# The head of an attention and mixture-of-experts kernel on one core: its first PE work and the order of its first products

## The chip, the cores and the metric

The kernel runs on one core of one Trainium2 chip. Its time is that of one execution on the device in microseconds: before the change the median of three runs is 1431.06 us (1430.62 to 1432.37). A core has TensorE (PE; its weight loads are shown as PEld), VectorE (DVE), ScalarE (ACT), GpSimd (POOL), the queue engine SyncE (SP) and 16 DMA engines.

## What is computed

The reference, cut to what matters here (N = 2048 rows, D = 512):

```python
xn = layernorm(x)                       # (2048, 512)
q = xn @ W_q.T + b_q ; k = xn @ W_k.T + b_k ; v = xn @ W_v.T + b_v
z = (q @ k.T) / sqrt(512) * adj ; z = where(z == 0, -10000, z)
x = x + relu(softmax(z, axis=1) @ v)
x = x + ffn(layernorm(x))               # a shared expert and 8 routed ones, top 2
```

All is float32. The kernel never forms q and k. It computes the product A = W_q.T W_k once and the scores from xn A xn.T. The biases then come in as a row c2 = b_k W_q (a term for each query), a vector c1 = W_k.T b_q (a term for each key channel, held with one value in each partition) and the scalar bb = b_q . b_k.

## The kernel before, in words

A float32 operand that is to be multiplied fast is split in two halves of the type fp32r: "h" is the operand copied by ACT, "l" is the operand less "h", by DVE (`minus`). `product` makes three matmuls from each pair of chunks (h by h, h by l, l by h), each 128 x 512 (PASSES, `product`, line 234). DC = 4 is the number of chunks of 128 in D, NT = 16 the number of row tiles of 128.

Each engine has one program written out by hand, and they wait for each other by named semaphores. `wait(engine, name, value)` issues a wait only where the value is above zero. The head, before the steady part, is this. SP loads the biases, the four chunks of W_q, the four of W_k, two tiles of x, W_v, and more of x. POOL writes constants and ends with the mask `before`; DVE and PE wait for that. DVE fills `bk_rep` (b_k along the free axis, 128 equal columns). PE then forms c2 in bank 6 by four plain float32 matmuls (L596), c1 and bb by 20 float32 matmuls with 2 columns (L604), the product A one output chunk at a time (`A_chunk(c)`, 12 matmuls into bank 4 + c), turns W_v by 16 transposes (L636), turns the first two tiles of normalised x (`turn_input`, L620) and starts the loop over row tiles, `values(t)`. For each row tile that loop has 4 transposes and 12 matmuls on PE; on DVE the statistics of x three tiles ahead (`measure`), its normalisation two ahead (`layer_norm`, L1197), and the low halves xnT_l and v_l; on POOL the power -1/2 (`power`) and xn times c2 (`bias_terms`, L508); on ACT its sum along the row (`bias_sum`) and the copies of the high halves. After it come the attention rows and then the experts.

Of the kernel before, what the change touches and what calls it, by code (L numbers as in the profile page):

```python
# [5 lines left out]
F32 = mybir.dt.float32  # L6
# [7 lines left out]
P = 128  # L14
# [4 lines left out]
def gnn_moe(nc, x, adj, w_q, b_q, w_k, b_k, w_v, b_v, w_r, wg_s, wu_s, wd_s, wg, wu, wd, out):  # L19
# [38 lines left out]
    with ExitStack() as ctx:  # L58
# [34 lines left out]
        x_late = at("x_late", 120 * K, [P, 2, D])  # L93
        c2_rep = at("c2_rep", 194 * K, [P, D])
# [4 lines left out]
        bk_rep = at("bk_rep", 192 * K, [P, DC, P])  # L99
# [46 lines left out]
        bqk = keep("bqk", [P, 2, DC])  # L146
        c1 = keep("c1", [P, DC])
        bb = keep("bb", [P, 1])
# [147 lines left out]
        CONSTS = 8  # L296
# [6 lines left out]
        def _(sp):  # L303
# [21 lines left out]
            wait(sp, "wv_turned", DC)  # L325
# [10 lines left out]
            def store(i):  # L336

                wait(sp, "x1_done", i + 1)
                sp.dma_start(rows(acc, i), x1[:]).then_inc(sem("x1_out"), 16)
                wait(sp, "x2T_done", i + 1)  # L340
# [39 lines left out]
            wait(sp, "y_ps", NT)  # L380
            wait(sp, "x2t_out", 16 * 4)
# [4 lines left out]
            wait(sp, "scores", 4 * NT)  # L386
# [11 lines left out]
            wait(sp, "sent", 64 * NT)  # L398
# [7 lines left out]
            wait(sp, "table", 1)  # L406
            wait(sp, "pad_row", 1)
# [17 lines left out]
            for b in range(1, E + 1):  # L425
                wait(sp, "gate", FC * b + 1)
# [7 lines left out]
                if b == 1:  # L434
                    wait(sp, "tail_turned", 1)
                    load_tail(2)
                first = sp.value_load(table[0:1, TAIL_FROM + b - 1:TAIL_FROM + b], min_val=1, max_val=TAILS - 1)
                end = sp.value_load(table[0:1, TAIL_FROM + b:TAIL_FROM + b + 1], min_val=2, max_val=TAILS - 1)
                with sp.Fori(first, end) as t:
                    wait(sp, "tail_turned", t + 1)  # L440
                    load_tail(t + 2)

            b = FIRST_SHARED
            wait(sp, "gate", FC * b + 1)
# [20 lines left out]
            for n in range(BLOCKS - FIRST_SHARED):
                wait(sp, f"out{n}", 64)
# [3 lines left out]
        def _(pool):  # L470
            pool.memset(ident[:], 0.0).then_inc(sem("pz"), 1)
            pool.memset(before[:], 1.0).then_inc(sem("pz"), 1)
            pool.memset(ones[:], 1.0).then_inc(sem("consts"), 1)
            pool.memset(neg_half[:], -0.5).then_inc(sem("consts"), 1)
            pool.iota(base[:], pattern=[[REGION, E]], base=0, channel_multiplier=0,
                      allow_small_or_imprecise_dtypes=True).then_inc(sem("consts"), 1)
            pool.iota(region[:], pattern=[[REGION, E]], base=0, channel_multiplier=0,
                      allow_small_or_imprecise_dtypes=True).then_inc(sem("consts"), 1)
            pool.iota(iota8[:], pattern=[[1, E]], base=0, channel_multiplier=0,
                      allow_small_or_imprecise_dtypes=True).then_inc(sem("consts"), 1)  # L480
            pool.iota(tail_no[:], pattern=[[1, TAILS]], base=1, channel_multiplier=0,
                      allow_small_or_imprecise_dtypes=True).then_inc(sem("consts"), 1)
# [1186 lines left out]
```

## Time and profile before

| | |
|---|---|
| median of 3 runs | 1431.06 us |
| profiled execution, its own time | 1431.42 us |
| its span | 1429.3 us |
| PE busy | 1417.1 us (99%), 7140 matmul records |
| DVE busy | 672.1 us (47%) |
| ACT busy | 438.1 us (31%) |
| POOL busy | 188.9 us (13%) |
| chain that ended last | PE 98%, DVE 1% |

The span runs from the first to the last recorded instruction, and 2.1 us of the execution's time lie around it. A plain float32 matmul shows as two records. A busy PE is one with a matmul in its pipe, whatever its clock. PEclk in a view is the granted clock of PE, 1.00 for 2.4 GHz and 0.50 for 1.2 GHz.

### The profile page before, as it was taken

Reading aid. Unit: us, or ns where it says so; the run is one execution under the profiler, and the core shown is the slowest. Engines: PE = TensorE matmul, PEld = TensorE weight load, DVE = VectorE, ACT = ScalarE, POOL = GpSimd, SP = SyncE. Lnnn points to the kernel's source line nnn. Section 1 sums busy time; section 2 is a strip of 40 time slices with the busy share of each in tenths; the row PEclk is TensorE's granted clock in tenths of the full one; section 3 lists DMA queues with packets and bytes.
Section 4 is the critical chain, followed back from the end, with each engine's and each line's share of the span. In section 5 each row is a group of like instructions: output and inputs, shape, how many; then the busy total and the mean of one; then the engine's idle time right before and its main releaser. Section 6 shows DMA issues by size and latency. Waiting matters only on the chain.

```text
span 1429.3 us, 19916 instructions
## 1 busy us (share of the span) xinstructions
PE 1417.1 (99%) x7140; PEld 1224.3 (86%) x7140; DVE 672.1 (47%) x1425; ACT 438.1 (31%) x705; POOL 188.9 (13%) x233
## 2 busy tenths in 40 slices
PE   8999999999999999999999999999999999999999
PEld 6788888888888888898999889898898989888887
DVE  4955656665666577543253425234152525242222
ACT  3521121222111235343243424234242525231211
POOL 1510111121112133011001010101101010100000
PEclk9999999999999999999999999999999999999999
DMA  4811222232213256272617134251435262621000
GB/s 145 247 58 65 99 72 73 73 99 85 81 66 118 73 178 235 89 213 54 197 31 214 29 74 156 44 200 34 117 109 151 78 160 86 183 88 60 0 30 30
DMA packets 81666, 149.81 MB, mean 105 GB/s; under 512 B 10464, under 2 KB 20704, under 8 KB 79536
## 3 DMA queue, kind: packets, MB, share of 16 engines
q1 hardware_dynamic: 65312, 117.76, 23.9%
q0 software_dynamic: 9760, 18.93, 6.7%
q10 hardware_dynamic: 6528, 12.22, 3.1%
q8 instruction: 43, 0.70, 0.2%
q14 instruction: 23, 0.19, 0.0%
HBM read 109.90 MB, written 40.04 MB: 105 GB/s over the span
## 4 chain that ended last, share of the span: by engine, by line
PE 98%; DVE 1%; DMA 0%; SPq 0%; issue 0%; POOL 0%; ACT 0%; DVEq 0%; POOLq 0%
PE bank L234 92%; PE bank L667 2%; PE bank L690 1%; PE bank L871 1%; PE bank L820 1%; PE bank L684 0%; DMA wk_raw<-in_L_gnn_W_k_dram 0%; PE bank L827 0%; PE bank L620 0%; PE bank L604 0%; SPq L312 0%; DVE y L1546 0%; PE bank L698 0%; PE bank L636 0%; DVE xn L1197 0%
## 5 line engine op out<-in xcount | busy, mean ns | idle before, releaser
L1514 DVE TENSOR_TENSOR hid<-bank,hid 128x384 f32<-128x384 f32 (+1 forms) x96 | 57.8, 602 | 355.6 <-PE bank L234 355.6
L234 PE MATMUL bank<-dn_h,hT_h 128*128 128x512 f32 x416 | 167.1, 402 | 0.3 <-DVE hT_l L1185 0.3
L234 PE MATMUL bank<-dn_h,hT_l 128*128 128x512 f32 x416 | 163.2, 392 | 0.0
L234 PE MATMUL bank<-dn_l,hT_h 128*128 128x512 f32 x416 | 162.8, 391 | 0.0
L234 PE MATMUL bank<-xq_h,gate_h 128*128 128x384 f32 (+1 forms) x384 | 136.2, 355 | 0.1
L234 PE MATMUL bank<-xq_h,gate_l 128*128 128x384 f32 (+1 forms) x384 | 136.1, 354 | 0.0
L234 PE MATMUL bank<-xq_l,gate_h 128*128 128x384 f32 (+1 forms) x384 | 135.7, 353 | 0.0
L234 PE MATMUL bank<-xq_h,up_h 128*128 128x384 f32 (+1 forms) x384 | 135.6, 353 | 0.0
L234 PE MATMUL bank<-xq_h,up_l 128*128 128x384 f32 (+1 forms) x384 | 135.4, 353 | 0.0
L234 PE MATMUL bank<-xq_l,up_h 128*128 128x384 f32 (+1 forms) x384 | 135.3, 352 | 0.0
L1089 ACT ACTIVATE hid<-bank 128x384 f32<-128x384 f32 (+1 forms) x96 | 50.7, 528 | 224.0 <-PE bank L234 224.0
L912 ACT ACTIVATE hT_h<-hid 128x384 fp32r<-128x384 f32 (+1 forms) x96 | 54.0, 563 | 180.8 <-DVE hid L1514 158.8
L234 PE MATMUL bank<-xnT_h,yT_h 128*128 128x512 f32 x256 | 103.8, 406 | 0.0
L234 PE MATMUL bank<-v_h,pT_h 128*128 128x512 f32 x256 | 103.7, 405 | 0.0
L234 PE MATMUL bank<-v_h,pT_l 128*128 128x512 f32 x256 | 100.3, 392 | 0.0
L234 PE MATMUL bank<-xnT_h,yT_l 128*128 128x512 f32 x256 | 100.1, 391 | 0.0
L234 PE MATMUL bank<-v_l,pT_h 128*128 128x512 f32 x256 | 100.0, 391 | 0.0
L234 PE MATMUL bank<-xnT_l,yT_h 128*128 128x512 f32 x256 | 100.0, 391 | 0.0
L234 PEld LDWEIGHTS bank<-dn_h,hT_l 128*128 128x128 f32 x416 | 78.0, 188 | 17.0
L234 PEld LDWEIGHTS bank<-dn_h,hT_h 128*128 128x128 f32 x416 | 78.2, 188 | 16.3 <-issue 2.1
L234 PEld LDWEIGHTS bank<-dn_l,hT_h 128*128 128x128 f32 x416 | 78.3, 188 | 13.8
L560 POOL DMA_INDIRECT acc<-y,q_owner x24 | 37.6, 1568 | 355.0 <-ACT y L912 300.6
(214 smaller groups left out, 2791.1 us busy)
## 6 DMA issues: line engine op xcount, KB each, us to landing
adj_t<-in_adj_dram SPq DMA_DIRECT2D x16, 1024.0 KB
gate_raw<-in_L_ffn_Wg_dram SPq DMA_DIRECT2D x16, 1024.0 KB, 5.4
up_raw<-in_L_ffn_Wu_dram SPq DMA_DIRECT2D x16, 1024.0 KB, 9.1
dn_raw<-in_L_ffn_Wd_dram SPq DMA_DIRECT2D x16, 1024.0 KB, 11.3
x_t<-in_x_dram SPq DMA_DIRECT2D x24, 256.0 KB, 4.3
slots<-x2row ACTq DMA_DIRECT2D x12, 512.0 KB, 4.3
e_x<-slots ACTq DMA_DIRECT2D x22, 256.0 KB, 2.7
acc<-x SPq DMA_DIRECT2D x16, 256.0 KB
```

What stands on the lines that cost most here:

```text
L234: mm = pe.matmul(o, lhs(a, c), rhs(b, c), start=first and n == 1, stop=last and n == 3 * len(chunks))
L560: pool.indirect_dma_start(acc, bass.IndirectOffsetOnAxis(ap=at_, axis=0), y[b % 2][:, k, :], None, compute_op=ALU.add).then_inc(sem("added ...
L667: mm = pe.transpose(bank[4 + g % 2][:, c * P:(c + 1) * P], sc[:, b, k * P:(k + 1) * P], ident[:])
L690: mm = pe.matmul(bank[7][:, 0:E], x2T[:, c, :], w_r_sb[:, c, :], start=c == 0, stop=c == DC - 1)
L820: mm = pe.transpose(bank[to][:, c * P:(c + 1) * P], e_x[:, q % 2, c * P:(c + 1) * P], ident[:])
L871: mm = pe.transpose(bank[5 + f][:, c * P:(c + 1) * P], hid[:, f, c * P:(c + 1) * P], ident[:])
L912: return act.activation(o, i, ACT.Copy) if scale is None else act.activation(o, i, ACT.Copy, scale=scale)
L1089: act.activation(hid[:, c % 2, 0:w], bank[c % 2][:, 0:w], ACT.Silu).then_inc(sem("silu"), 1)
L1514: dve.tensor_tensor(hid[:, c % 2, 0:w], bank[2 + c % 2][:, 0:w], hid[:, c % 2, 0:w], ALU.mult).then_inc(sem("hid"), 1)
```

## The change

Only the head changes. All other lines of the diff write a wait whose value is above zero as `engine.wait_ge(sem(name), value)`, which issues the same instruction; behind the head the engines' instructions are those of before.

- SP loads the chunks of W_q and W_k in turn (q0, k0, q1, k1, ...), and ACT and DVE split them in that order.
- POOL first writes a tile `idle` of zeros (128 x 512). PE runs 14 matmuls (WARM) of it by itself into bank 3, which nothing reads. The semaphores of the constants become one, `setup`, with numbered steps.
- b_k and b_q are both spread to 128 columns and split in halves on DVE (`replicated`, 8 instructions each). c2 becomes three fp32r matmuls for each chunk of W_q (`c2_part`), 12 in all, in bank 2. c1 becomes a full row of 512 columns, equal in all partitions, by 12 fp32r matmuls behind A (`c1_row`, bank 4), of which DVE takes the diagonal of each block of 128 by four multiply-and-sum instructions with the identity. The scalar bb is summed from the product of the biases, by one DVE instruction and one matmul with one column.
- A is summed by chunks of the contracted axis: `A_part(o)` makes 12 matmuls, three into each of banks 4 to 7, and only the last part ends all four. W_v is turned in two halves around `A_part(3)`.
- DVE does the two first `measure` and `layer_norm` ahead of c2's copy, and the copies before_r and ones_r between them. On ACT the copies of A come behind those of W_v.

```diff
@@ SP
-            for raw, w, name in ((wq_raw, w_q, "wq"), (wk_raw, w_k, "wk")):
-                for c in range(DC):
+            for c in range(DC):
+                for raw, w, name in ((wq_raw, w_q, "wq"), (wk_raw, w_k, "wk")):
                     sp.dma_start(raw[:, c, :], w.rearrange("(p c) n -> p c n", c=DC)[:, c, :]).then_inc(sem(f"in_{name}{c}"), 16)
@@ POOL
+            pool.memset(idle[:], 0.0).then_inc(sem("setup"), 1)
...
@@ PE
-            pe.wait_ge(sem("consts"), CONSTS)
-            ...
+            pe.wait_ge(sem("setup"), SETUP["idle"])
+            for n in range(WARM):
+                pe.matmul(bank[3][:], idle[:, 0:P].bitcast(F32R), idle[:].bitcast(F32R), start=True, stop=True)
+            pe.wait_ge(sem("setup"), SETUP["triangle"])
+            def c2_part(o):
+                pe.wait_ge(sem("bias_parts"), DC + o + 1)
+                pe.wait_ge(sem("wq_l"), o + 1)
+                mm = product(pe, bank[2][:], lambda a, o: bk[a][:, o, :], lambda b, o: wq[b][:, o, :], range(o, o + 1),
+                             first=o == 0, last=o == DC - 1)
+                if o == DC - 1:
+                    mm.then_inc(sem("c2_ps"), 1)
+            def A_part(o):
+                pe.wait_ge(sem("wq_l"), o + 1)
+                pe.wait_ge(sem("wk_l"), o + 1)
+                for c in range(DC):
                     mm = product(pe, bank[4 + c][:], lambda a, o: wq[a][:, o, c * P:(c + 1) * P],
                                  lambda b, o: wk[b][:, o, :], range(o, o + 1), first=o == 0, last=o == DC - 1)
-                mm.then_inc(sem("A_ps"), 1)
+                    if o == DC - 1:
+                        mm.then_inc(sem("A_ps"), 1)
+            def c1_row():
+                pe.wait_ge(sem("bias_parts"), 4 * DC)
+                product(pe, bank[4][:], lambda a, o: bq[a][:, o, :], lambda b, o: wk[b][:, o, :], range(DC))
+                pe.wait_ge(sem("dot_parts"), 1)
+                pe.wait_ge(sem("triangle"), 2)
+                pe.wait_ge(sem("A_done"), 2)
+                pe.matmul(bank[5][:, 0:1], ones_r[:].bitcast(F32), bqk_sum[:], start=True, stop=True).then_inc(sem("biases"), 1)
@@ DVE
+            def replicated(o, n, done):
+                for c in range(DC):
+                    dve.tensor_scalar(o["h"][:, c, :], ones[:], bqk[:, n, c:c + 1], None, ALU.mult).then_inc(sem("bias_parts"), 1)
+                for c in range(DC):
+                    dve.wait_ge(sem("bias_parts"), done + c + 1)
+                    dve.scalar_tensor_tensor(out=o["l"][:, c, :], in0=ones[:], scalar=bqk[:, n, c:c + 1],
+                                             in1=o["h"][:, c, :].bitcast(F32), op0=ALU.mult, op1=ALU.subtract
+                                             ).then_inc(sem("bias_parts"), 1)
-            dve.tensor_copy(c1[:], bank[7][:, 0:2 * DC].rearrange("p (c a) -> p c a", a=2)[:, :, 0]).then_inc(sem("c1_done"), 1)
...
             dve.wait_ge(sem("biases"), 1)
+            for c in range(DC):
+                dve.tensor_tensor_reduce(out=diag[:], in0=bank[4][:, c * P:(c + 1) * P], in1=ident[:], scale=1.0, scalar=0.0,
+                                         op0=ALU.mult, op1=ALU.add, accum_out=c1[:, c:c + 1]).then_inc(sem("c1_done"), 1)
+                dve.wait_ge(sem("c1_done"), c + 1)
```

PE's first instructions before (the names are the tiles, and a number behind one tells its copies apart):

```order
L596 MATMUL bank6<-wq_raw_70,bk_rep_85 128x512 [waits in_wq0,bk_rep,consts]
L596 MATMUL bank6<-wq_raw_70,bk_rep_85 128x512 [waits in_wq1]
L596 MATMUL bank6<-wq_raw_70,bk_rep_85 128x512 [waits in_wq2]
L596 MATMUL bank6<-wq_raw_70,bk_rep_85 128x512 [waits in_wq3]
L604 MATMUL bank7<-bqk_137,wk_raw_69 128x2 [waits in_wk2,in_wk1,in_wk3,in_wk0,in_b]
L604 MATMUL bank7<-bqk_137,wk_raw_69 128x2 x15
L604 MATMUL bank7<-bqk_137,bk_rep_85 128x2 x4
L234 MATMUL bank4<-wk_h_74,wq_h_72 128x512 [waits wk_l,wq_l]
L234 MATMUL bank4<-wk_l_75,wq_h_72 128x512
...
L234 MATMUL bank4<-wk_h_74,wq_h_72 128x512 [waits wk_l]
```

And now:

```order
L605 MATMUL bank3<-idle_90 128x512 [waits setup]
L605 MATMUL bank3<-idle_90 128x512 x13
L240 MATMUL bank2<-wq_h_72,bk_h_86 128x512 [waits wq_l,bias_parts,setup]
L240 MATMUL bank2<-wq_l_73,bk_h_86 128x512
L240 MATMUL bank2<-wq_h_72,bk_l_87 128x512
L240 MATMUL bank4<-wk_h_74,wq_h_72 128x512 [waits wk_l,wq_l]
L240 MATMUL bank4<-wk_l_75,wq_h_72 128x512
L240 MATMUL bank4<-wk_h_74,wq_l_73 128x512
L240 MATMUL bank5<-wk_h_74,wq_h_72 128x512
...
L240 MATMUL bank2<-wq_h_72,bk_h_86 128x512 [waits wq_l,bias_parts]
...
L240 MATMUL bank4<-wk_h_74,wq_h_72 128x512 [waits wk_l,wq_l]
```

The float32 matmuls with 512 and with 2 columns have gone; before, A filled bank 4 first. Now the zeros stand first, three matmuls of c2 lead each part of A, and each part goes on from bank to bank.

PE's end of the head before, up to `values(0)` in bank 2:

```order
L234 MATMUL bank7<-wk_h_74,wq_h_72 128x512 [waits wk_l]
...
L234 MATMUL bank7<-wk_h_74,wq_l_73 128x512
L620 MATMUL bank1<-ident_133,xn_78 128x128 [waits ln1_done,wvT_l]
L620 MATMUL bank1<-ident_133,xn_78 128x128 x3
L234 MATMUL bank2<-wvT_h_76,xnT_h_49 128x512 [waits xnT_l]
```

And now, where x's first tile is turned, the rest of W_v, the row c1 and bb follow:

```order
L240 MATMUL bank7<-wk_h_74,wq_l_73 128x512
L651 MATMUL bank0<-ident_138,xn_78 128x128 [waits ln1_done,wvT_l]
L651 MATMUL bank0<-ident_138,xn_78 128x128 x3
L643 MATMUL bank2<-ident_138,wv_raw_71 128x128 [waits c2_done]
L643 MATMUL bank2<-ident_138,wv_raw_71 128x128 x3
L643 MATMUL bank3<-ident_138,wv_raw_71 128x128 x4
L240 MATMUL bank4<-wk_h_74,bq_h_88 128x512 [waits bias_parts,A_done]
...
L638 MATMUL bank5<-bqk_sum_143,ones_r_140 128x1 [waits A_done,triangle,dot_parts]
L651 MATMUL bank1<-ident_138,xn_78 128x128 [waits ln1_done]
...
L240 MATMUL bank2<-wvT_h_76,xnT_h_49 128x512 [waits xnT_l,wvT_l]
```

The row c1 stands between the rest of W_v and the second turned tile, and bb waits for A's second chunk.

DVE before, from A's third chunk to the second layer norm ahead of the loop's steady pace:

```order
L1185 TENSOR_TENSOR A_l<-bank,A_h 128x512 [waits A_h]
L1185 TENSOR_TENSOR xnT_l<-bank,xnT_h 128x4x128 [waits xnT_h]
L1185 TENSOR_TENSOR A_l<-bank,A_h 128x512 [waits A_h]
L1185 TENSOR_TENSOR xnT_l<-bank,xnT_h 128x4x128 [waits xnT_h]
L1197 TENSOR_SCALAR xn<-x_late,mv,rstd 128x512 [waits rstd,sq_terms,xn_turned]
L1189 BN_STATS stat<-x_late 128x6 [waits x_in3]
```

And now, between A's chunks and the same layer norm:

```order
L1222 TENSOR_TENSOR A_l<-bank,A_h 128x512 [waits A_h] x3
L1313 ISA diag,c_144<-bank,ident 128x128 [waits biases]
L1313 ISA c_144 128x1
L1313 ISA diag,c_144<-bank,ident 128x128 [waits c1_done]
...
L1313 ISA diag,c_144<-bank,ident 128x128 [waits c1_done]
L1313 ISA c_144 128x1
L1316 COPY bb<-bank 128x1 [waits c1_done]
L1222 TENSOR_TENSOR xnT_l<-bank,xnT_h 128x4x128 [waits xnT_h]
L1234 TENSOR_SCALAR xn<-x_late,mv,rstd 128x512 [waits rstd,sq_terms,xn_turned]
L1226 BN_STATS stat<-x_late 128x6 [waits x_in3]
```

Each diagonal is two rows (multiply and sum, and the read of the sum) with a wait ahead of the next; they stand ahead of xnT_l and the layer norm of tile 2.

## Rows read from the trace of the kernel before

**Rows 1.** waits of PE: engine, line, waited for, total, times, longest.
```profile
PE bank L596 <- DMA wq_raw<-in_L_gnn_W_q_dram: 5.6, 1, 5.6
```

**Rows 2.** windows: stretch, length, busy (instructions) by engine, PEclk, DMA share, GB/s.
```profile
17.30:22.80 5.50, 5.50 (x14) 4.34 (x15) 0.23 (x2) 0.00 (x0) 0.00 (x0) 0.50 0.04 11
40.00:45.00 5.00, 3.37 (x18) 2.61 (x17) 4.86 (x12) 1.80 (x6) 2.99 (x4) 1.00 0.92 238
```

**Rows 3.** timeline of PE: start us, length us, engine, line, operation, names.
```profile
12.30 3.70 PE L604 MATMUL bank<-bqk,wk_raw 128*128 128x2 f32 x32 [1.21 <-DMA wk_raw<-in_L_gnn_W_k_dram]
...
17.34 0.77 PE L234 MATMUL bank<-wk_h,wq_h 128*128 128x512 f32 x1
17.91 0.63 PE L234 MATMUL bank<-wk_l,wq_h 128*128 128x512 f32 x1
18.34 0.63 PE L234 MATMUL bank<-wk_h,wq_l 128*128 128x512 f32 x1
...
25.30 0.40 PE L234 MATMUL bank<-wk_h,wq_l 128*128 128x512 f32 x1
25.53 1.91 PE L636 MATMUL bank<-ident,wv_raw 128*128 128x128 f32 x16
...
33.22 0.60 PE L620 MATMUL bank<-ident,xn 128*128 128x128 f32 x4
33.57 0.48 PE L234 MATMUL bank<-wvT_h,xnT_h 128*128 128x512 f32 x1
...
41.90 0.47 PE L234 MATMUL bank<-wvT_h,xnT_h 128*128 128x512 f32 x1 [1.63 <-DVE v_l L1185]
```

**Rows 4.** timeline of PE's weight loads, 8 to 10.1 us.
```profile
8.26 0.34 PEld L596 LDWEIGHTS bank<-wq_raw,bk_rep 128*128 128x128 f32 x1 [0.52 <-issue]
9.11 0.29 PEld L596 LDWEIGHTS bank<-wq_raw,bk_rep 128*128 128x128 f32 x1 [0.52 <-issue]
9.64 0.19 PEld L596 LDWEIGHTS bank<-wq_raw,bk_rep 128*128 128x128 f32 x1 [0.24 <-issue]
10.07 0.19 PEld L596 LDWEIGHTS bank<-wq_raw,bk_rep 128*128 128x128 f32 x1 [0.24 <-issue]
```

**Rows 5.** timeline of ACT, 5 to 13 us.
```profile
5.45 1.98 ACT L912 ACTIVATE wq_h<-wq_raw 128x512 fp32r<-128x512 f32 x3 [3.20 <-DMA wq_raw<-in_L_gnn_W_q_dram]
7.65 0.63 ACT L912 ACTIVATE wq_h<-wq_raw 128x512 fp32r<-128x512 f32 x1 [0.22 <-DMA wq_raw<-in_L_gnn_W_q_dram]
8.40 0.63 ACT L912 ACTIVATE wk_h<-wk_raw 128x512 fp32r<-128x512 f32 x1
10.40 0.63 ACT L912 ACTIVATE wk_h<-wk_raw 128x512 fp32r<-128x512 f32 x1 [1.37 <-DMA wk_raw<-in_L_gnn_W_k_dram]
11.51 1.31 ACT L912 ACTIVATE wk_h<-wk_raw 128x512 fp32r<-128x512 f32 x2 [0.48 <-DMA wk_raw<-in_L_gnn_W_k_dram]
```

**Rows 6.** timeline of DVE, 14 to 36 us.
```profile
14.06 0.68 DVE L1189 BATCH_NORM_STATS2 stat<-x_t 128x6 f32<-128x512 f32 x1
...
15.07 0.68 DVE L1189 BATCH_NORM_STATS2 stat<-x_t 128x6 f32<-128x512 f32 x1
...
28.01 1.88 DVE L1185 TENSOR_TENSOR wvT_l<-bank,wvT_h 128x512 fp32r<-128x512 f32 x3
...
35.15 0.69 DVE L1185 TENSOR_TENSOR xnT_l<-bank,xnT_h 128x512 fp32r<-128x512 f32 x1 [0.40 <-ACT xnT_h L912]
```

**Rows 7.** timeline of POOL, up to 4 us.
```profile
0.96 0.20 POOL L471 MEMSET ident<- 128x128 f32 x1 [0.29 <-POOLq L1656]
...
3.17 0.52 POOL L493 MEMSET x2row<- 128x512 f32 x1
```

**Rows 8.** groups of DVE by line: form, count, busy us, mean ns.
```profile
L1313 DVE CUSTOM_DVE_ANT_0 sc<-sc,fill 128x512 f32<-128x512 f32 x64 | 44.3, 693 | 9.8 <-DVE fill L1309 6.9 <-issue 2.1
...
L1398 DVE CUSTOM_DVE_ANT_0 rsel<-route,rank 128x8 f32<-128x8 f32 x32 | 5.4, 168 | 4.9 <-DVE route L1398 2.3 <-DVE rank L1396 2.3
L1313 DVE DVE_READ_ACCUMULATOR2_ANT mx<- 128x1 f32 x64 | 5.3, 83 | 0.0
```

More of the change, by code:

```diff
@@ L295, in gnn_moe @@
         RANKED = 13
-        CONSTS = 8
+        WARM = 14
+        SETUP = {name: n + 1 for n, name in enumerate((
+            "idle", "ident_zeros", "before", "ones", "neg_half", "base", "region",
+            "iota8", "tail_no", "tok", "owner_zeros", "owner_fill", "ident", "triangle", "zero"))}
         CLEARS = 12
@@ L434, in _ @@
                 if b == 1:
-                    wait(sp, "tail_turned", 1)
+                    sp.wait_ge(sem("tail_turned"), 1)
                     load_tail(2)
@@ L472, in _ @@
-            pool.memset(before[:], 1.0).then_inc(sem("pz"), 1)
-            pool.memset(ones[:], 1.0).then_inc(sem("consts"), 1)
-            pool.memset(neg_half[:], -0.5).then_inc(sem("consts"), 1)
+            pool.memset(idle[:], 0.0).then_inc(sem("setup"), 1)
+            pool.memset(ident[:], 0.0).then_inc(sem("setup"), 1)
+            pool.memset(before[:], 1.0).then_inc(sem("setup"), 1)
+            pool.memset(ones[:], 1.0).then_inc(sem("setup"), 1)
+            pool.memset(neg_half[:], -0.5).then_inc(sem("setup"), 1)
@@ L590, in _ @@
         def _(pe):
-            pe.wait_ge(sem("consts"), CONSTS)
-            pe.wait_ge(sem("bk_rep"), DC)
-            for o in range(DC):
-                pe.wait_ge(sem(f"in_wq{o}"), 16)
-                mm = pe.matmul(bank[6][:], bk_rep[:, o, :], wq_raw[:, o, :], start=o == 0, stop=o == DC - 1)
-            mm.then_inc(sem("c2_ps"), 1)
-            pe.wait_ge(sem("in_b"), 32)
-            for o in range(DC):
-                pe.wait_ge(sem(f"in_wk{o}"), 16)
-            for c in range(DC + 1):
-                for o in range(DC):
-                    lhs = wk_raw[:, o, c * P:(c + 1) * P] if c < DC else bk_rep[:, o, :]
-                    mm = pe.matmul(bank[7][:, 2 * c:2 * c + 2], lhs, bqk[:, :, o], start=o == 0, stop=o == DC - 1)
@@ L605, in _ @@
-            mm.then_inc(sem("biases"), 1)
-            def A_chunk(c):
-                for o in range(DC):
-                    wait(pe, "wk_l", o + 1)
+            pe.wait_ge(sem("setup"), SETUP["idle"])
[9 more added lines that the diff above has]
+                    mm.then_inc(sem("c2_ps"), 1)
@@ new lines, in c1_row, with turn_values @@
+            def c1_row():
[5 more added lines that the diff above has]
+                pe.matmul(bank[5][:, 0:1], ones_r[:].bitcast(F32), bqk_sum[:], start=True, stop=True).then_inc(sem("biases"), 1)
+            def turn_values(c):
+                for o in range(DC):
+                    mm = pe.transpose(bank[c][:, o * P:(o + 1) * P], wv_raw[:, o, c * P:(c + 1) * P], ident[:])
+                mm.then_inc(sem("wv_turned"), 1)
@@ L623, in values @@
             def values(t):
-                wait(pe, "xnT_l", t + 1)
+                pe.wait_ge(sem("xnT_l"), t + 1)
                 wait(pe, "v_l", t - 1)
@@ L1242, in _ @@
             measure(0)
             measure(1)
+            dve.tensor_copy(before_r[:], before[:]).then_inc(sem("triangle"), 1)
+            layer_norm(0)
+            dve.tensor_copy(ones_r[:], ones[:]).then_inc(sem("triangle"), 1)
+            layer_norm(1)
+            dve.wait_ge(sem("c2_ps"), 1)
+            dve.tensor_copy(c2_rep[:], bank[2][:]).then_inc(sem("c2_done"), 1)
+            values_turned(0)
+            values_turned(1)
+            measure(2)
+            A_chunk(0)
+            inputs(0)
```

261 lines of the change are left out of this document (132 added, 129 removed).

## The prediction

> **What bounds the kernel now.** I read the shares of the page first: PE is busy for 1417.1 of 1429.3 us, and the chain that ended last runs over PE for 98% of the span. So only what makes PE start earlier, wait less or do less counts. The view of PE's waits then shows where its idle time lies: 5.6 us ahead of the first matmul, until the first chunk of W_q lands [rows 1], 1.2 us ahead of the matmuls with 2 columns, and 1.6 us in the third row tile, for DVE's v_l [rows 3]. All of it is in the first 42 us, where the change lies. Behind 42 us PE hardly waits, so what the head saves stays saved.
>
> Next I read PE's clock. In the windows the granted clock is 0.50, that is 1.2 GHz, from 17.3 to 22.8 us [rows 2]. The timeline shows it at work: matmuls of 512 columns begin 0.43 us apart there (17.91, 18.34) and 0.23 us apart later (25.30, 25.53) [rows 3]. What PE did before the fall was to idle for 1.2 us and then run 40 records with 2 columns. The first matmuls are slow too: the weight loads of c2's matmuls begin 0.85 us apart up to 9.11 us and 0.43 us apart from 9.64 us on [rows 4]. PE began at 5.56 us, so it took some 3.8 us of float32 work to come up to 2.4 GHz.
>
> Last I read when the chunks of weights land, off ACT's timeline: it takes the first at 5.45, waits for the fourth until 7.65, has the fifth by 8.40, and waits for the sixth, seventh and eighth until 10.40, 11.51 and some 12.2 us [rows 5]. The product A starts only at 17.34 [rows 3], behind c2, c1 and bb, and `values(0)` at 33.57. That is the stretch to shorten.
>
> **The change, part by part.** Times are from the start of the span.
>
> Zeros. A memset of 128 x 512 on POOL takes 0.52 us, and POOL's first one starts at 0.96 [rows 7], so PE can start at 1.5. With the clock coming up after 3.8 us, as before, 9 of the 14 run at 0.43 and 5 at 0.23: 3.9 + 1.1 = 5.0 us, ending at 6.5. The other end is that the clock doesn't rise among them at all: 14 x 0.43 = 6.0, ending at 7.5. Nothing waits for them before about 6.9 (below). I take the first. POOL's other constants come 0.4 us later, and so does DVE's start; the first split of weights is at 6.1 and covers that.
>
> Splitting. Each chunk costs ACT 0.66 us and DVE 0.60 to 0.69 (three in 1.88) [rows 5, 6]. The order is now q0, k0, q1, k1 and so on, so with the landings above DVE has q0 split at 6.8, k0 at 7.5, q1 at 8.1, k1 at 9.0, q2 at 9.8, k2 at 11.8, q3 at 12.9 and k3 at 13.5.
>
> PE's work up to `values(0)`, at 2.4 GHz. One matmul of 512 columns is 0.228 us, a transpose (1.91 - 0.27) / 15 = 0.11, four of them with what follows 0.35, and a record of the small float32 matmuls 3.70 / 32 = 0.11 [rows 3].
> - c2: 4 x 3 x 0.228 = 2.7
> - A: 48 x 0.228 = 10.9
> - W_v turned: 16 x 0.11 = 1.8; x turned twice: 0.7
> - c1: 12 x 0.228 = 2.7; bb: two records, 0.2
> - three changes from float32 to fp32r at 0.1 each (17.34 to 17.91 and 33.57 begin with such a longer one): 0.3
>
> The sum is 19.4 us. It starts at 6.85, with q0 split. Part o of A starts at 7.5, 11.0, 14.4 and 18.8, in each case behind its chunks' splits (7.5, 9.0, 11.8, 13.5), so PE is no longer bound by the weights after 7.5. All DMA of the head has landed by 17.3, as the DMA share of 0.04 behind it shows [rows 2], and W_v is wanted at 17.9. `values(0)` then starts at 6.85 + 19.4 = 26.25 instead of 33.57: 7.3 us earlier. Of that, 10 us come from starting A at 7.5 instead of 17.34 and 2.7 us from never falling to 1.2 GHz in it (13 matmuls x 0.2), against c2 and c1, which now stand inside the chain.
>
> DVE beside it. After k3 at 13.5 come 8 instructions for b_q (128 x 128). Forms of 8 and 512 elements of the same kind take 0.17 and 0.69 [rows 8], so by the line between them one of 128 is 0.29, and 0.2 to 0.25 from start to start; 1.9 us, until 15.6 with the product of the biases. Two `measure` take 1.0 each [rows 6], then come two normalisations of 0.6 and two small copies: 19.3. The copy of c2 (c2 done on PE at 18.0) and two of W_v's halves end at 21.1. The first turn of x is wanted on PE at 21.5: ready by 0.4 us. Then measure(2), A's first chunk, xnT_l, W_v's two others and A's three others take DVE to 26.3; c1's row and bb are done at about 26.1.
>
> The diagonals. Four times a multiply-and-sum of 128 x 128 and the read of the sum, each waited for: 0.29 + 0.08 [rows 8] + 0.04 for the wait = 0.41; four 1.65 and bb's copy 0.15. By the forms around, one pair costs at least 0.17 + 0.08 and at most 0.69 + 0.08, that is 1.0 to 3.1 us for four. So xnT_l of tile 1 starts at 28.15. PE gets by without it until values(1). But behind it stand the layer norms of tiles 2 and 3, which PE's turns wait for, two measures and v_l. Before, xnT_l of tile 1 started at 35.15 [rows 6] and PE went on, behind v_l of tile 0, at 41.90 [rows 3]: 6.75 us later. All of that chain is DVE and POOL work that doesn't change, so PE can start values(2) at 28.15 + 6.75 = 34.9. By its own work it would be there at 33.1, so the old wait of 1.6 us stays and is some 1.8 to 2.2 us now. DVE still sets this point; it came 7.0 us earlier, not 7.3.
>
> After it PE is the slower of the two again, as before, and nothing else is changed. The saving is 7.0 us. Against the profiled execution: 1431.42 - 7.0 = 1424.4; the median stands 0.36 below that execution, so against it 1424.06. I say 1424.0.
>
> The Trainium skill, "TensorE: Matmul & The Clock Gate", section "What's actually happening", says that what warms PE is time spent busy and not a count of matmuls, and that one kernel showed 6, 11 or 14 cold ones in different runs. This trace agrees with the slow start (3.8 us [rows 4]) and has one case only. By 14 cold ones here, all the zeros would be slow and the forecast 0.6 us later, by 6 cold ones nothing would change, since PE has to wait for q0 in either case.
>
> **The rivals.**
> - A. The zeros don't bring the clock up (their data don't switch, or they stop too early), and it rises only under the real work, 3.8 us behind 6.85. Then 9 matmuls cost 0.2 more: 1.8 us, saving 5.2, 1425.9. For it: no row shows a matmul on zeros. Against it: nothing in the trace hangs on data, the first rise came under matmuls like any.
> - B. DVE is late for the first turn of x. It has only 0.4 us to spare at 21.5 and 16 small instructions that the trace doesn't price. At 0.69 each the 8 for b_q cost 5.5 instead of 1.9; all of DVE behind it, the diagonals too, comes 3.6 us later, saving 3.4: 1427.7. With diagonals at 0.77 as well the saving is 2.0: 1429.1. Against it: small forms were short wherever they stand.
> - C. Nothing to be seen: the head is shorter, but the row tiles are bound by DVE behind it, because x tiles or POOL come no earlier, and the saving is given back in the tiles up to values(15). It would give 1430 to 1431. Against it: the loads of tiles 4 and 5 wait for layer norms that come earlier too, and PE didn't wait in any tile behind the third.
> - D. Slower: the clock falls in the row tiles. PE now idles some 0.5 us ahead of turning tile 2 and about 2 us ahead of values(2), close together. If it then stays at 1.2 GHz, a row tile of 12 matmuls costs 12 x 0.2 = 2.4 us more. One fall like that of 17 to 22.8 us costs 2.7 and leaves a gain; from three tiles on (7.2 us) the change is a loss, and five, with 12 us, would give 1436. Against it: the idle 1.6 us there left the granted clock at 1.00 before [rows 2].
>
> **How the numbers follow.** The forecast has 0.70, A 0.13, B 0.08, C 0.05, D 0.04. For the range: the diagonals at 0.25 a pair and b_q's instructions at the lower price give 1.0 to 1.4 us more of saving, until PE's own work binds at 8.2 or so, hence 1422.7. At the other end diagonals at 0.77 (1.5 less) with A (1.8 less, partly the same time) give 1427.0; B and beyond are left out. Faster or slower by 0.2%, 2.9 us, is about what can be told from no change. The forecast, A and nearly all of B are faster: 0.90. Same: C and the end of B, 0.06. Slower: 0.04.
>
> **What would show it.** In the profile after: 14 matmuls of `idle` from 1.5 us, the later ones 0.23 apart; c2's first at 6.9; A's parts at 7.5, 11.0, 14.4 and 18.8 without a wait; granted clock 1.00 through 17 to 23 us; `values(0)` at 26.3, values(2) at 34.9 behind a wait of about 2 us for v_l. A is right if the matmuls behind 6.9 stand 0.43 apart, B if PE waits ahead of turning x, C if PE waits in the tiles behind the third, D if matmuls there are 0.43 apart. The forecast is wrong if values(2) starts later than 37.

## The result, and the profile after

The changed kernel takes 1423.92 us (median of 5 runs, 1423.89 to 1424.09), the one before, run beside it, 1430.62 us (5 runs, 1428.88 to 1432.37). The ratio is 0.9953, with a 95% interval of 0.9939 to 0.9968: 6.7 us less, where 7.0 were forecast. The interval is 4.6 to 8.7 us on that scale, so a hit within 0.3 us is partly luck. Its width comes from the kernel before: in 17 more runs of it the times went from 1428.71 us, with a mean granted clock of 0.999, to 1433.84 us, with 0.996. The changed kernel shows 1.00 in every run. The two profiled executions take 1424.09 and 1431.42 us, with spans of 1422.4 and 1429.3 us. PE is busy for 1415.2 us of the span (99%).

PE's waits in the kernel after (engine, line, waited for: total, times, longest), which answer to [rows 1]:

```profile
PE bank L240 <- DVE v_l L1222: 1.6, 1, 1.6
PE bank L605 <- POOL idle L481: 1.5, 1, 1.5
PE bank L240 <- DVE hT_l L1222: 0.3, 1, 0.3
PE bank L651 <- DVE xn L1234: 0.3, 1, 0.3
```

The 5.6 us for the first chunk of weights are 1.5 us for the zeros' memset, the 1.2 us ahead of the 2-column matmuls have gone, the wait for v_l in the third row tile is as long as before, and a wait of 0.3 us ahead of turning x's third tile is new.

PE's timeline after (start, length, engine, line, operation, names), which answers to [rows 3]:

```profile
1.54 6.04 PE L605 MATMUL bank<-idle 128*128 128x512 f32 x14 [1.54 <-POOL idle L481]
7.42 0.40 PE L240 MATMUL bank<-wq_h,bk_h 128*128 128x512 f32 x1
7.65 0.39 PE L240 MATMUL bank<-wq_l,bk_h 128*128 128x512 f32 x1
...
8.11 0.39 PE L240 MATMUL bank<-wk_h,wq_h 128*128 128x512 f32 x1
...
18.32 1.03 PE L643 MATMUL bank<-ident,wv_raw 128*128 128x128 f32 x8
19.11 0.48 PE L240 MATMUL bank<-wk_h,wq_h 128*128 128x512 f32 x1
...
21.93 0.60 PE L651 MATMUL bank<-ident,xn 128*128 128x128 f32 x4
22.37 1.04 PE L643 MATMUL bank<-ident,wv_raw 128*128 128x128 f32 x8
23.16 0.48 PE L240 MATMUL bank<-wk_h,bq_h 128*128 128x512 f32 x1
...
26.00 0.28 PE L638 MATMUL bank<-bqk_sum,ones_r 128*128 128x1 f32 x2
26.14 0.63 PE L651 MATMUL bank<-ident,xn 128*128 128x128 f32 x4
26.53 0.48 PE L240 MATMUL bank<-wvT_h,xnT_h 128*128 128x512 f32 x1
...
29.83 0.66 PE L651 MATMUL bank<-ident,xn 128*128 128x128 f32 x4 [0.32 <-DVE xn L1234]
...
35.29 0.47 PE L240 MATMUL bank<-wvT_h,xnT_h 128*128 128x512 f32 x1 [1.61 <-DVE v_l L1222]
```

From 7.42 to `values(0)` at 26.53 no row carries a wait, and the first two real matmuls stand 0.23 apart: the clock is up when they begin. The stretch holds 19.1 us of work. Before, PE needed 21.3 us from 12.30 to 33.57, though c2 already lay behind it, because A and the small matmuls fell to 1.2 GHz [rows 2, 3]. So PE reaches `values(0)` 7.0 us earlier, of which 4.9 come from starting this stretch at 7.42 instead of 12.30 and 2.2 from its being shorter. `values(2)` starts 6.6 us earlier (35.29 for 41.90), and so does the first matmul of the scores (73.71 for 80.32): what the head saved was kept through all row tiles.

The same windows as [rows 2], after:

```profile
17.30:22.80 5.50, 5.50 (x34) 4.72 (x33) 3.63 (x8) 1.90 (x4) 1.85 (x2) 1.00 0.33 99
40.00:45.00 5.00, 5.00 (x28) 4.14 (x27) 4.90 (x11) 1.99 (x6) 3.25 (x4) 1.00 0.90 238
```

The granted clock (third number from the end) is 1.00 where it was 0.50, and PE runs 34 records in the stretch where it ran 14.

DVE after, from the last split of weights to `values(2)`, which answers to [rows 6]; then ACT and POOL:

```profile
11.58 0.69 DVE L1222 TENSOR_TENSOR wk_l<-wk_raw,wk_h 128x512 fp32r<-128x512 f32 x1
12.19 0.87 DVE L1253 TENSOR_SCALAR bq_h<-ones,bqk 128x128 fp32r<-128x128 f32 x4
...
18.51 0.69 DVE L1300 COPY c_rep<-bank 128x512 f32<-128x512 f32 x1 [1.10 <-PE bank L240]
...
26.80 0.28 DVE L1313 CUSTOM_DVE_ANT_0 diag<-bank,ident 128x128 f32<-128x128 f32 x1
27.00 0.08 DVE L1313 DVE_READ_ACCUMULATOR2_ANT c<- 128x1 f32 x1
27.12 0.29 DVE L1313 CUSTOM_DVE_ANT_0 diag<-bank,ident 128x128 f32<-128x128 f32 x1
...
28.20 0.68 DVE L1222 TENSOR_TENSOR xnT_l<-bank,xnT_h 128x512 fp32r<-128x512 f32 x1
28.79 0.98 DVE L1234 TENSOR_SCALAR xn<-x_late,mv,rstd 128x512 f32<-128x512 f32 x1
...
31.54 1.40 DVE L1234 TENSOR_SCALAR xn<-x_late,mv,rstd 128x512 f32<-128x512 f32 x1 [0.77 <-POOL rstd L510]
...
34.46 0.68 DVE L1222 TENSOR_TENSOR v_l<-bank,v_h 128x512 fp32r<-128x512 f32 x1
```

```profile
26.81 0.60 ACT L947 ACTIVATE xnT_h<-bank 128x512 fp32r<-128x512 f32 x1 [1.19 <-PE bank L651]
27.31 0.62 ACT L978 ACTIVATE spent<-spent 128x512 f32<-128x512 f32 x1
```
```profile
28.19 1.30 POOL L519 TENSOR_TENSOR spent<-xn,c_rep 128x512 f32<-128x512 f32 x1 [5.62 <-ACT spent L978]
...
31.37 1.28 POOL L519 TENSOR_TENSOR spent<-xn,c_rep 128x512 f32<-128x512 f32 x1
```

A diagonal is 0.28 and 0.08 us, 0.32 to 0.34 from one to the next. POOL's second product `spent` waits until ACT has summed the first, and the change put that sum (`bias_sum(0)`) behind the copy xnT_h of x's second tile (`inputs(1)`); it was ahead of it. The same normalisation `xn` takes 0.98 and 1.40 us here. It takes 0.55 at 16.87, where POOL is idle (0.54 at 24.08 in the kernel before). Both long ones began while POOL's product `spent` ran and ended 0.28 and 0.29 us after it (28.19 + 1.30 = 29.49 and 28.79 + 0.98 = 29.77; 32.65 and 32.94). The subtraction xnT_l, which reads PSUM, lies beside the same product and keeps its 0.68. (From `values(2)` on, every xn up to 48 us takes 1.04 to 1.06 us in the same way, but PE no longer waits for it.) The kernel before had the same two meetings:

```profile
35.75 0.62 DVE L1197 TENSOR_SCALAR xn<-x_late,mv,rstd 128x512 f32<-128x512 f32 x1
...
38.14 1.41 DVE L1197 TENSOR_SCALAR xn<-x_late,mv,rstd 128x512 f32<-128x512 f32 x1 [0.77 <-POOL rstd L499]
```

POOL's product of x's second tile ran there from 34.79 to 36.08, and xn ended at 36.37, again 0.29 after it. So POOL's product sets the end of xn in both kernels, though before it did so by only 0.08 us (0.62 for 0.54). That product starts 6.6 us earlier than before (28.19 for 34.79), xn ends 6.6 us earlier (29.77 for 36.37), and `values(2)` starts 6.6 us earlier.

### The profile page after: what moved, and what is told of

Its sections match the earlier page's. It is cut to its first block, busy times and chain, and to the rows that moved or that the text cites. A ratio compares the mean times of both kernels' runs of the same rounds, so it can differ in the third digit from the quotient of the medians.

```text
span 1422.4 us, 19926 instructions
## 1 busy us (share of the span) xinstructions
PE 1415.2 (99%) x7132; PEld 1224.3 (86%) x7132; DVE 676.1 (48%) x1446; ACT 437.7 (31%) x705; POOL 189.3 (13%) x234
## 4 chain that ended last, share of the span: by engine, by line
PE 99%; DVE 1%; POOL 0%; issue 0%; ACT 0%; POOLq 0%; DVEq 0%
PE bank L240 92%; PE bank L702 2%; PE bank L725 1%; PE bank L906 1%; PE bank L855 1%; PE bank L719 0%; PE bank L651 0%; PE bank L605 0%; PE bank L862 0%; DVE y L1604 0%; PE bank L733 0%; PE bank L643 0%; DVE xn L1234 0%; POOL spent L519 0%; DVE dn_l L1222 0%
```

## The experiments

Each edit is against the changed kernel, unless said otherwise. Times are medians; the kernel before was run beside each.

**No zeros.** The disputed point of rival A: whether matmuls on zeros bring the clock up.

```diff
-        WARM = 14
+        WARM = 0
```

> The changed kernel without its 14 matmuls on zeros. Theory (zeros bring the clock up, as any matmul does): in the changed kernel they end at 7.4 us, with PE's spacing falling from 0.43 to 0.23 us at their very end, some 5.6 us after PE starts. Without them c2's first matmul starts at 6.7 and the slow spacing lasts 3.8 us (as in the kernel before) to 5.6 us: 9 to 13 matmuls at 0.2 us more, less the earlier start of 0.75. A ends 1.1 to 1.9 us later; DVE waits 0.6 us less for that than PE, so values(2) and the time come 0.5 to 1.3 us later: 1424.4 to 1425.2. Rival (zeros do nothing, the clock rises on its own or under any work at 7.1 us): PE begins 0.7 earlier and the time is 1423.2 to 1423.9.

1426.87 us, ratio 0.9969 (0.9956 to 0.9982). PE's timeline:

```profile
6.93 0.77 PE L240 MATMUL bank<-wq_h,bk_h 128*128 128x512 f32 x1 [6.93 <-DVE wq_l L1222]
7.49 0.63 PE L240 MATMUL bank<-wq_l,bk_h 128*128 128x512 f32 x1
...
10.48 0.57 PE L240 MATMUL bank<-wk_h,wq_l 128*128 128x512 f32 x1
10.88 0.40 PE L240 MATMUL bank<-wk_h,wq_h 128*128 128x512 f32 x1
11.12 0.39 PE L240 MATMUL bank<-wk_l,wq_h 128*128 128x512 f32 x1
```

Nine matmuls start 0.4 us or more apart, up to 10.88. So the zeros do bring the clock up, and rival A is out. `values(0)` and `values(2)` both come 1.4 us later (27.97, 36.72). The size I had put at 0.5 to 1.3 was too small: I counted on slack of DVE that would hide part of it, and there is none. The medians are 2.9 us apart. Part of the rest can be seen in the traces: PE is 1.4 us later than in the changed kernel's trace up to 300 us and 2.5 us later from 600 us on. Most of that comes at one matmul of the attention rows, which starts at 508.79 without a wait in the changed kernel and here at 511.20, behind a wait of 0.48 us for DVE's pT_l:

```profile
508.79 0.48 PE L240 MATMUL bank<-v_h,pT_h 128*128 128x512 f32 x1
```
```profile
511.20 0.50 PE L240 MATMUL bank<-v_h,pT_h 128*128 128x512 f32 x1 [0.48 <-DVE pT_l L1222]
```

So the order of things on DVE there can add to, or take from, what the head gives. Why it falls differently was not followed up.

**Zeros alone, in the kernel before.**

```diff
@@ POOL
+            pool.memset(idle[:], 0.0).then_inc(sem("pz"), 1)
@@ PE
+            pe.wait_ge(sem("pz"), 1)
+            for n in range(14):
+                pe.matmul(bank[3][:], idle[:, 0:P].bitcast(F32R), idle[:].bitcast(F32R), start=True, stop=True)
```

> The kernel before with the 14 matmuls on zeros ahead of its first one, nothing else. Theory: nothing gained, within 0.5 us of the kernel before. c2's eight records start at 7.4 instead of 5.56 but take 0.43 us each, 3.4 us, and end at 10.9; the 2-column matmuls wait for the last chunk of W_k until 12.2 in either case, and the granted clock still falls at about 16 to 17 us. Rival (PE having been kept busy, the clock doesn't fall at 16 to 23 us): 2.7 us faster than before, granted clock 1.00 there.

1431.81 us, ratio 1.0006 (0.9995 to 1.0017): no difference. PE's timeline, then a window:

```profile
7.38 3.59 PE L601 MATMUL bank<-wq_raw,bk_rep 128*128 128x512 f32 x8
12.73 5.94 PE L609 MATMUL bank<-bqk,wk_raw 128*128 128x2 f32 x32 [1.76 <-DMA wk_raw<-in_L_gnn_W_k_dram]
18.54 1.84 PE L609 MATMUL bank<-bqk,bk_rep 128*128 128x2 f32 x8
20.24 0.77 PE L235 MATMUL bank<-wk_h,wq_h 128*128 128x512 f32 x1
```
```profile
14.00:18.00 4.00, 4.00 (x20) 4.00 (x20) 2.45 (x7) 0.00 (x0) 1.12 (x2) 0.50 0.86 302
```

c2's records stand 0.43 us apart from the first, the fast pace of [rows 4], but the last chunk of W_k still comes only at 12.73, and the clock falls at 14 us and is down under A's first nine matmuls. Only 11 of the 40 small records had begun by then. In this execution `values(0)` starts at 35.63, 2.1 us later than in the profile before, since the fall came earlier and lasted longer; the ten runs go from 1430.94 to 1434.91 us, and the medians show none of it. Zeros only pay together with an order of work that can use the fast clock.

**A by output chunks.** c2 first, then A one output chunk at a time, with all of W_q loaded and split ahead of W_k, as before.

```diff
-            def A_part(o):
-                pe.wait_ge(sem("wq_l"), o + 1)
-                pe.wait_ge(sem("wk_l"), o + 1)
-                for c in range(DC):
+            def A_part(c):
+                pe.wait_ge(sem("wq_l"), DC)
+                for o in range(DC):
+                    wait(pe, "wk_l", o + 1)
@@ SP, and ACT and DVE alike
-            for c in range(DC):
-                for raw, w, name in ((wq_raw, w_q, "wq"), (wk_raw, w_k, "wk")):
+            for raw, w, name in ((wq_raw, w_q, "wq"), (wk_raw, w_k, "wk")):
+                for c in range(DC):
```

> The changed kernel with W_q loaded and split ahead of W_k, c2 in one piece and A summed one output chunk at a time, as before. Theory (the order by chunks is worth next to nothing once c2 fills the time): c2 runs from 7.4 to about 10.2 us, A's first output waits for the last split of W_k at 12.3, with 9 of its 12 matmuls done by then, and the head's product ends 0.1 to 0.6 us later: 1423.9 to 1424.5. Rival (that order is what lets A start early): A effectively starts when W_k has landed, 3 to 4 us later, of which the time shows 2.5 or more: above 1426.4.

1426.24 us, ratio 0.9964 (0.9950 to 0.9979). PE waits 0.19, 0.18 and 0.31 us for splits at 7.07, 10.50 and 11.74, and `values(0)` starts at 27.62, 1.1 us later than with the sum by chunks. I had expected 0.1 to 0.6, the rival 2.5 or more. By the trace the truth lies nearer to the first; PE stays 1.1 to 1.25 us behind up to the end there, in the fastest of the five runs (1425.32 us). The median, 2.3 us above the changed kernel's, is nearer to the rival, and why the other four runs (up to 1427.25) are slower no trace shows. So the order by chunks, the largest part of the diff, is worth some 1.1 of the 7.0 us at `values(0)`, or 1.4 counted from c2's start, which was 0.35 us earlier here. Of the rest, the zeros are 1.4 and the small matmuls 2.7, or 3.2 counted from c2's start (next experiment). What is left would be c2 on split halves and A's earlier start with it, 1.8 us or less by difference. No run tried it alone, and effects taken away one at a time need not add up.

**The small matmuls of c1 and bb, in their new place.** It takes only the high halves of W_k and b_k into c1 and bb.

```diff
-                product(pe, bank[4][:], lambda a, o: bq[a][:, o, :], lambda b, o: wk[b][:, o, :], range(DC))
-                ...
+                for c in range(DC + 1):
+                    for o in range(DC):
+                        lhs = (wk["h"][:, o, c * P:(c + 1) * P] if c < DC else bk["h"][:, o, :]).bitcast(F32)
+                        mm = pe.matmul(bank[4][:, 2 * c:2 * c + 2], lhs, bqk[:, :, o], start=o == 0, stop=o == DC - 1)
```

> The changed kernel with c1 and bb by 20 plain float32 matmuls with 2 columns, at the place where the row of c1 stood, and two plain copies on DVE in place of the diagonals. It takes the h halves of W_k and b_k alone, so c1 and bb lack their low halves. Theory A (the clock fell in the kernel before because of many 2-column matmuls): 40 records at 0.11 are 4.5 us against 3.0, values(0) starts 1.5 us later at 28.0, and the granted clock falls in or behind them, for some 5 to 6 us; the time is 1426 to 1428. Theory B (it fell because PE had idled before them): the granted clock stays 1.00, values(0) at 28.0; DVE does 1.1 us less, so values(2) is at about 35.0 to 35.4 and the time 1423.8 to 1424.4.

1425.92 us, ratio 0.9958 (0.9943 to 0.9972). PE's timeline and two windows:

```profile
22.92 3.97 PE L637 MATMUL bank<-bqk,wk_h 128*128 128x2 f32 x32
26.75 1.85 PE L637 MATMUL bank<-bqk,bk_h 128*128 128x2 f32 x8
```
```profile
22.00:26.00 4.00, 4.00 (x39) 4.00 (x37) 3.34 (x7) 3.05 (x6) 0.25 (x1) 1.00 0.00 0
...
27.00:32.00 5.00, 5.00 (x19) 4.42 (x20) 1.98 (x5) 1.21 (x3) 1.03 (x1) 0.50 0.00 0
```

PE was busy without a gap from 22 us on, and the granted clock is 1.00 up to 26 us, when 29 of the 40 small records had begun, and 0.50 from 27 to 32. So a run of matmuls with 2 columns brings the clock down by itself, and theory B is out. That the idle time ahead of it had no part before is not shown: with zeros in the kernel before, the clock fell after 11 such records behind 1.76 us of idle time. Here the fall costs 8 of the next matmuls 0.2 us each and the small ones themselves 5.5 us against 3.0 for the row c1 and bb. `values(0)` comes at 29.20, 2.7 us later, and `values(2)` at 37.29, 2.0 us later, though DVE has no diagonals there. That is what c1 as a full row is worth. I had put `values(0)` at 28.0 and was 1.2 us short, mostly since I priced the small records at their fast pace throughout.

**The changed kernel once more**, as a control beside the next ones.

> The changed kernel once more, as the base for the three runs beside it: values(2) at 35.3 us, with PE waiting 1.6 us ahead of it. The matmuls on zeros end where the clock lets them, 6.7 to 7.4 us.

1424.19 us, ratio 0.9947 (0.9930 to 0.9964). The 14 zeros take 5.04 us in this execution instead of 6.04, and c2 starts at 6.74, just behind q0's split. `values(2)` is at 34.73, xn takes 0.97 and 1.41.

**Diagonals late.** They move from ahead of xnT_l of tile 1 to the loop's tile NT - 3, ahead of their first reader.

```diff
             A_chunk(3)
-            dve.wait_ge(sem("biases"), 1)
-            for c in range(DC):
-                dve.tensor_tensor_reduce(...)
-            ...
@@ DVE, in the loop over row tiles
+                if t == NT - 3:
+                    dve.wait_ge(sem("biases"), 1)
+                    for c in range(DC):
+                        dve.tensor_tensor_reduce(...)
+                    ...
```

> The changed kernel with the four diagonals and bb's copy moved on DVE from ahead of xnT_l of tile 1 into the loop behind tile 13's work, where no statistics are left to do. Theory (they stand in the chain that values(2) waits for): they took 1.4 us (26.80 to 28.20), but xnT_h of tile 1 comes from ACT only at 27.4, so DVE starts xnT_l at 27.4 instead of 28.2; values(2) at 34.5 instead of 35.3, and the time 0.8 us under the changed kernel's run beside it. Rival (the chain over ACT's sum and POOL's product is what sets it, the diagonals lie beside it): 0 to 0.2 us.

1422.55 us, ratio 0.9936 (0.9919 to 0.9952), 1.6 us below the control. DVE and POOL:

```profile
27.54 0.54 DVE L1234 TENSOR_SCALAR xn<-x_late,mv,rstd 128x512 f32<-128x512 f32 x1
29.86 0.55 DVE L1234 TENSOR_SCALAR xn<-x_late,mv,rstd 128x512 f32<-128x512 f32 x1 [0.78 <-POOL rstd L510]
```
```profile
27.67 1.55 POOL L519 TENSOR_TENSOR spent<-xn,c_rep 128x512 f32<-128x512 f32 x1 [5.62 <-ACT spent L978]
30.15 1.42 POOL L519 TENSOR_TENSOR spent<-xn,c_rep 128x512 f32<-128x512 f32 x1 [0.42 <-ACT spent L978]
```

Twice what I expected. Without the diagonals DVE reaches both normalisations ahead of POOL's product; they take 0.54 and 0.55 us, and it is POOL that is held up (1.55 and 1.42 for 1.29). So whichever starts first goes on. The wait for v_l ahead of `values(2)` is gone (it starts at 32.76), and a wait of 0.23 us ahead of `values(3)` is what is left.

**ACT's sum earlier.** The sum of tile 0 goes ahead of the copy of x's first tile and that of tile 1 ahead of the second, each earlier than in the kernel before, so that POOL's product, which waits for it, is over when DVE comes to xn.

```diff
             A_chunk(0)
+            bias_sum(0)
             inputs(0)
...
-            inputs(1)
-            bias_sum(0)
             bias_sum(1)
+            inputs(1)
```

> The changed kernel with ACT's sum of tile 0 moved ahead of the copy of x's first turned tile, and that of tile 1 ahead of the second, so that POOL's product of tile 1 runs at about 21 us instead of beside DVE's normalisation of tile 2. Theory (that normalisation took 0.98 instead of 0.54 us because POOL ran beside it): 0.54 us again, values(2) 0.4 us earlier, the time 0.4 us less. Rival (its length has another cause, or ACT's later copy of xnT_h takes the gain): no change or up to 0.5 us more.

1424.13 us, ratio 0.9946 (0.9929 to 0.9962), 0.1 us from the control: no difference that can be told. In its trace xn of tile 2 takes 0.54, that of tile 3 still 1.40, and `values(0)` to `values(2)` takes 8.32 us for 8.76. The 0.4 us that the theory wanted are there, but in that execution the zeros ran slow (6.19 us), and the time doesn't show the gain. For the time of the kernel it is inconclusive.

**Both.** Diagonals late and ACT's sum early.

> Both edits of the two runs before in one kernel. If each is worth what is expected alone and they add up: values(2) at 34.1, 1.2 us under the changed kernel. PE by its own work would be there at 33.1, so it still waits about 1 us.

1423.16 us, ratio 0.9942 (0.9925 to 0.9958): 1.0 us below the control and 0.6 above diagonals late alone. From `values(0)` to `values(2)` it takes 7.58 us, where diagonals late alone takes 6.74. The gains don't add: with the sum early, POOL's product of tile 2 starts at 29.87, and xn of tile 3 at 30.04 finds it running and takes 1.41 us, where it took 0.55 without that edit.

**POOL's product short.** For tiles 1 and 2 it takes 8 of 512 columns, so that part of the sum along the row is left out; the diagonals stay in the chain.

```diff
-                pool.tensor_tensor(spent[:], xn[:, t % 2, :], c2_rep[:], ALU.mult).then_inc(sem("sq_terms"), 1)
+                n = 8 if t in (1, 2) else D
+                pool.tensor_tensor(spent[:, 0:n], xn[:, t % 2, 0:n], c2_rep[:, 0:n], ALU.mult).then_inc(sem("sq_terms"), 1)
```

> The changed kernel with POOL's product of tiles 1 and 2 done for 8 of its 512 columns alone, which leaves the rest of that term out; all else stays, the diagonals too. Theory (a normalisation on DVE that begins while POOL's product runs ends only 0.29 us after it: 28.79 + 0.98 = 29.77 against 29.49, 31.54 + 1.40 = 32.94 against 32.65): those of tiles 2 and 3 take 0.54 us each instead of 0.98 and 1.40, values(2) starts 7.5 us behind the start of xnT_l of tile 1's predecessor chain instead of 8.76 behind values(0), 1.3 us earlier, and the time is 1.2 to 1.4 us under the changed kernel's (1424.0 to 1424.2), if the clock's rise falls as there. Rival (they are long for another reason): no difference.

1423.38 us, ratio 0.9942 (0.9926 to 0.9957), 0.8 below the control. DVE:

```profile
28.74 0.54 DVE L1235 TENSOR_SCALAR xn<-x_late,mv,rstd 128x512 f32<-128x512 f32 x1
31.05 0.55 DVE L1235 TENSOR_SCALAR xn<-x_late,mv,rstd 128x512 f32<-128x512 f32 x1 [0.77 <-POOL rstd L510]
```

Both normalisations are short with DVE's own order unchanged, so it is POOL's product that lengthens them. `values(0)` to `values(2)` takes 7.47 us for 8.76: 1.3 us less. The median shows 0.8 of the 1.2 to 1.4 us expected. The trace has 0.5 us of the difference: PE waits 0.27 us for pT_l at 508.02, at the matmul that started without a wait in the changed kernel, so that its lead over that kernel's trace is 1.3 us before this point and 0.7 us after it.

**Diagonals late, once more.**

> The kernel with the diagonals late once more, with more rounds: 1.4 to 1.7 us under the changed kernel, 1422.4 to 1422.8, as in its first run (1422.55). If that was luck in how POOL and DVE fall in time, it is 0.8 under it as first expected, 1423.3.

1422.52 us (1422.26 to 1423.07), ratio 0.9934 (0.9921 to 0.9948). It repeats: about 9.5 us under the kernel before and 1.4 to 1.7 under the changed one. It is the fastest version run, and computes everything.

**Diagonals late with 11 zeros**, so that q0 never waits for slow ones.

> The kernel with the diagonals late and 11 matmuls on zeros instead of 14. In the seven profiles so far with 14, they ended between 6.5 and 7.7 us, by when the clock rose, and the first split of W_q stood ready at 6.6 to 7.0. With 11 they end by 6.3 at the latest, so c2 always starts on its input. Theory (the clock rises at its own time as long as PE is busy, zeros or not): where it rises late, 3 real matmuls run slow instead of 3 zeros and the start is up to 0.7 earlier; 0 to 0.4 us gained in the median. Rival (the short idle of 0.3 to 0.9 us ahead of c2 keeps the clock down for longer): 0.5 to 1.5 us lost.

1423.02 us, ratio 0.9939 (0.9925 to 0.9952). c2's first two matmuls run slow (c2 starts at 6.79), `values(0)` at 26.40. The median is 0.5 us above that with 14 zeros, with ranges that overlap (1422.82 to 1423.84 and 1422.26 to 1423.07): the lower end of what the rival gave and not the gain of the theory. The head of this execution lies inside the range of those with 14 (25.97 to 26.71), so one trace can't say whether the short idle time ahead of c2 has a part in it. Fewer zeros bring nothing that shows, and I keep 14.

## Why the prediction was right, point by point

- **The bound.** Right. Taking the zeros away, or putting back the small matmuls or the old order of A, costs 1.1 us or more each at `values(0)`; PE works without a wait from 7.42 us until the turn of x's third tile at 29.83.
- **The fall of the clock.** The prediction has it behind the idle 1.2 us and 40 small records. The rows of PE in the trace before show it earlier, behind 35 of them: they start 0.11 us apart up to 16.09 and 0.21 apart from 16.27 on. The sum wasn't touched by this, since it only needs the small matmuls gone.
- **The zeros.** The mechanism was right; the size was the dearer of my two ends. 14 took 5.9 us up to c2, so that some 13 were slow where I took 9, and c2 began at 7.42, not at 6.85, though q0 was split at 6.65. Over the ten profiled executions with 14 zeros their row is 4.99 to 6.19 us long. The Trainium skill ("TensorE: Matmul & The Clock Gate", "What's actually happening"), which tells of a number of cold matmuls that differs from run to run, agrees. The price is up to 0.7 us at `values(0)` (25.97 to 26.71 in the seven with PE's head unchanged). In the medians it can't be told: the control's profiled execution is 0.6 us ahead of the changed kernel's at `values(2)` and 0.1 us ahead at the end.
- **PE's work to `values(0)`.** 19.4 us forecast, 19.1 measured; the sum by kinds of matmul held. With the later start this gives 26.53 for 26.25.
- **Weights and splits.** k3 was split at 12.27, forecast 13.5; A's parts at 8.11, 11.51, 14.91 and 19.11 (11.0, 14.4 and 18.8 forecast for the last three) wait for none.
- **Diagonals.** 1.32 us for four, forecast 1.65, bounds 1.0 to 3.1. What was off is the step from one to the next, 0.33 and not 0.41: the read starts before the multiply-and-sum's row has ended. xnT_l of tile 1 at 28.20, forecast 28.15, since PE's later bb made up for it.
- **From xnT_l to `values(2)`.** 7.09 us, forecast 6.75. This is the step that was mis-sized. I took DVE's own chain from xnT_l on, with its old length, as what sets `values(2)`, and so counted DVE's 7.0 us. But its second link, xn of tile 2, ends 0.29 us behind POOL's product in both kernels, and that product came only 6.6 us earlier: it waits for ACT's sum, which the change put behind the copy of x's second tile. The old row, 0.62 us at 35.75 against 0.54 elsewhere, already was such a meeting, and I had read neither it nor ACT's new order. The runs show the price: with POOL's product short the stretch from `values(0)` is 1.3 us shorter with DVE's order unchanged.
- **The sum.** `values(2)` at 35.29, forecast 34.9; saving there 6.6, forecast 7.0, and 6.7 in the medians. The misses are small and partly cancel (c2 0.6 later, PE's work 0.3 shorter, the diagonals 0.3 shorter, the meeting with POOL's product 0.3 dearer), and against the control the saving is 7.7 us (1424.19 for 1431.91). So the mechanism held, and the closeness of the number is partly luck.
- **Rivals.** A is out by the run without zeros (its cost is real, 1.4 us). B is out: DVE waited 1.10 us for c2 at 18.51 and PE didn't wait ahead of x's first turn. C is out: 6.61 us at `values(2)` and the same 6.61 at the scores. D is out: the granted clock stays at 1.00 after the idle 0.3 and 1.6 us (windows above).

What stays open: what c2 on split halves is worth alone; whether idle time has a part in the fall of the clock; why the median by output chunks is 2.3 us up when its traced execution is 1.2; and what makes PE wait up to 0.5 us for pT_l near 509 us in some executions and not in others, which takes back 0.3 to 0.5 us of what the control and the kernel with POOL's product short had gained in the head.

## What to carry to other kernels

Before a stretch is carried over from the old trace with its old length, look in it for instructions of one form with two lengths, and at what a neighbour engine runs beside the long ones: it may be the neighbour that sets the end, and its releaser that has to be followed through the change. Work that nobody reads until later (here the diagonals) belongs behind the chain that the bottleneck waits for. And a fast clock has to be spent: the zeros alone gained nothing, and with the reordered head they were worth 1.4 us at its end. Last, follow a gain to the end of the trace: 500 us behind the head, a wait for another engine added up to 0.5 us or took as much back.

## What the runs showed of the hardware

- A DVE normalisation (TENSOR_SCALAR, float32, both sides in SBUF, 128 x 512) takes 0.54 us alone. Started while POOL's 1.29 us product runs, it ends 0.28 or 0.29 us after POOL's end, wherever within the product it started (lengths of 0.62, 0.98, 1.40 and 1.41 us). Started 0.13 or 0.29 us ahead of POOL, it keeps its 0.54, and POOL's takes 1.55 or 1.42. The subtractions beside the same product, which read PSUM, keep 0.68. The Trainium skill ("Advanced Engine Details and Errata", "Mode Summary") says that DVE's second SBUF port is shared with GpSimd and that the two then block each other. Its section "Instruction Support" gives tensor_scalar, which is the normalisation, a two-port mode and tensor_tensor, the subtraction, none. These traces agree; no view shows the mode, so that this is the cause was not shown.
- A run of float32 matmuls with 2 columns brings PE from 2.4 to 1.2 GHz without any idle time before or between them: granted clock 1.00 up to 26 us, with 29 of the records begun, and 0.50 from 27 to 32. In the kernel before, with 1.2 us of idle time ahead of them, 35 had begun when it fell; with zeros added there and 1.8 us idle, 11.
- Matmuls on zeros bring it up like others: behind 14 of them the first real one runs at 2.4 GHz, behind 11 the third. Without them it took 3.9 us of real ones (6.93 to 10.88).
